# Fifty in place of 38 products of constants ahead of the combination of a mixture of experts

## The diff under test

The count of the products of constants ahead of the combination goes from 38 to 50. Each is one 128x128 weight load and 512 columns in bfloat16. Nothing else is touched.

```diff
                 last.then_inc(s["fin_mm"], 1)

-            keep_clock(2, 38)
+            keep_clock(2, 50)
             for t in range(5):
                 pe.wait_ge(s[f"eo_st{t}"], 16 * ((NE - 1) * expert_stores(t, FIRST_PLACES) + expert_stores(t, PLACES_SP[t])
                                                  + (len(PLACES_ACT) if t >= 3 else 0)))
```

## The program it belongs to

```python
x = x + attention(gated_experts(x, itok))                # parts 1 and 2
z = shared_and_private_experts(x, itok)                  # part 3
scales = softmax(relu(relu(z @ rW1 + rb1) @ rW2 + rb2) @ rW3 + rb3)   # part 4, the router
topk_scales, topk_experts = top_k(scales, 2)
hh = relu(einsum('ebnc,ech->ebnh', dispatched, eW1) + eb1)            # part 5, 8 experts
eout = einsum('ebnh,ehc->ebnc', hh, eW2) + eb2
gathered = where(keep, eout[e_flat, b_idx, pos_c], 0)
x = x + sum(topk_scales * gathered, axis=2)              # the combination
```

## The kernel as it stood

| what | value |
|---|---|
| time, median of 3 runs | 2444.25 us (2439.24 to 2452.64) |
| the profiled execution's own time | 2444.82 us |
| its span | 2443.2 us |
| TensorE (PE) busy | 2355.5 us, 96% of the span |
| VectorE (DVE) busy | 1180.6 us, 48% |
| ScalarE (ACT) busy | 1082.1 us, 44% |
| GpSimd (POOL) busy | 293.1 us, 12% |
| share of the chain that ended last: PE | 86% |
| granted TensorE clock, last of 40 slices | 7 tenths (9 is 90% or more) |

### One profiled run, no edit

How to read it: one execution, slowest core, us unless ns; L and a number is a source line. 1 busy time by engine, 2 the same in 40 slices (tenths; PEclk the granted TensorE clock), 3 DMA queues, 4 the chain that set the end, 5 groups by cost and what they waited for, 6 DMA issues and landing times.

```text
span 2443.2 us, 51787 instructions
## 1 busy us (share of the span) xinstructions
PE 2355.5 (96%) x18964; PEld 1544.5 (63%) x18965; DVE 1180.6 (48%) x2340; ACT 1082.1 (44%) x2082; POOL 293.1 (12%) x466
## 2 busy tenths in 40 slices
PE   6999999998999799999999999999999999989998
PEld 2444688885877544444444888888544444458886
DVE  5553355446889543333332445445444444444443
ACT  3553355443666443333332444433344454446662
POOL 0000000002333000000000111110000000004565
PEclk9999999999999899999999999999999999989997
DMA  3330011102333231121110233342111111012334
GB/s 122 104 103 35 27 53 52 34 18 55 88 95 84 58 129 60 37 72 47 43 43 35 92 116 112 116 145 76 61 52 35 34 34 34 34 52 80 104 98 119
DMA packets 165285, 170.63 MB, mean 70 GB/s; under 512 B 98932, under 2 KB 143348, under 8 KB 156164
## 3 DMA queue, kind: packets, MB, share of 16 engines
q1 hardware_dynamic: 139300, 80.87, 11.3%
q0 software_dynamic: 20720, 72.47, 8.8%
q10 hardware_dynamic: 5104, 15.12, 2.0%
HBM read 107.57 MB, written 51.38 MB: 65 GB/s over the span
## 4 chain that ended last, share of the span: by engine, by line
PE 86%; SPq 4%; ACT 4%; issue 2%; DVE 2%; DMA 2%; POOL 1%; POOLq 0%; DVEq 0%; ACTq 0%
PE ps L731 32%; PE ps L748 25%; PE ps L995 14%; PE ps L1114 4%; PE ps L1126 4%; PE ps L984 3%; SPq L500 2%; SPq L499 2%; DMA arena<-in_x 1%; ACT arena L1300 1%; ACT misc L1301 1%; PE ps L1150 1%; PE ps L1009 1%; SPq L580 1%; PE ps L823 0%
## 5 line engine op out<-in xcount | busy, mean ns | idle before, releaser
L731 PE MATMUL ps<-xh,arena 128*128 (+1 forms) x5376 | 909.1, 312 | 18.2 <-DVE xh L1538 10.3
L748 PE MATMUL ps<-misc,arena 128*128 128x256 f16 (+1 forms) x4128 | 726.0, 312 | 9.1 <-DVE misc L1701 6.0
L731 PEld LDWEIGHTS ps<-xh,arena 128*128 (+1 forms) x5376 | 527.5, 98 | 290.4 <-issue 25.5
L748 PEld LDWEIGHTS ps<-misc,arena 128*128 (+1 forms) x4128 | 401.8, 98 | 224.0 <-issue 7.0
L1705 DVE SCALAR_TENSOR_TENSOR misc<-ps,misc 128x256 f16<-128x256 f32 (+1 forms) x480 | 254.9, 531 | 494.0 <-ACT misc L1227 492.2
L1227 ACT ACTIVATE misc<-ps 128x256 f16<-128x256 f32 (+1 forms) x480 | 225.0, 469 | 527.1 <-PE ps L731 527.1
L995 PE MATMUL ps<-arena 128*128 128x512 f16 x1536 | 337.2, 379 | 0.0
L995 PEld LDWEIGHTS ps<-arena 128*128 128x128 f16 x1536 | 148.0, 98 | 172.9
L1952 DVE TENSOR_TENSOR arena<-misc,arena 128x512 f16<-128x512 f32 x128 | 88.6, 692 | 229.0 <-ACT arena L1361 229.0
L1699 DVE TENSOR_TENSOR arena<-ps,misc 128x256 f32<-128x256 f32 (+1 forms) x208 | 105.2, 506 | 144.0 <-ACT misc L1223 143.0
L1223 ACT ACTIVATE misc<-ps 128x256 f32<-128x256 f32 (+1 forms) x208 | 93.5, 449 | 162.4 <-PE ps L731 162.3
(11 more groups left out here) (248 smaller groups left out, 2136.0 us busy)
## 6 DMA issues: line engine op xcount, KB each, us to landing
wstage<-in_m_w POOLq DMA_DIRECT2D x16, 1024.0 KB, 5.7
parts_d<-misc POOLq DMA_DIRECT2D x64, 256.0 KB, 2.5
arena<-src_d SPq DMA_DIRECT2D x64, 256.0 KB, 3.8
src_d<-misc SPq DMA_DIRECT2D x24, 512.0 KB, 3.1
arena<-parts_d ACTq DMA_DIRECT2D x12, 1024.0 KB, 7.9
wstage<-in_c_wi POOLq DMA_DIRECT2D x6, 1024.0 KB, 5.5
wstage<-in_r_w POOLq DMA_DIRECT2D x5, 1024.0 KB, 5.5
cexp_d<-misc SPq DMA_DIRECT2D x18, 256.0 KB, 2.5
```

The lines of the kernel that those rows point to most:

```text
L731: last = mm(ps[:, bank, col:col + p.n], weight(off, half, g, wp, k * F + f * 128), xh[:, xp, k, ds(start, p.n)], start=(k == 0 and n == 0) ...
L748: last = mm(ps[:, 4 + 2 * half + m, 0:p.n], weight(place[0], half, 2 if p.gated else 1, wp, f * D + m * 128), hid[:, st % 4, hp, 0:p.n], s ...
```

## Measured

The edit hardly moved the run time (-0.19%).

| | before | after |
|---|---|---|
| median of 20 runs | 2447.3 us (2439.24 to 2454.71) | 2442.84 us (2436.22 to 2448.73) |
| ratio of after to before | | 0.9981, 95% interval 0.9972 to 0.9989 |
| span of the profiled execution | 2443.2 us | 2441.2 us |
| PE clock, last of 40 slices | 7 tenths | 9 tenths (90% or more) |

The kernel became faster by 0.19%, about 4.6 us (2447.3 x 0.0019), with an interval of 2.7 to 6.9 us. VectorE, ScalarE, GpSimd and SyncE execute the same instructions in the same order as before, and TensorE's only difference is the count of products of constants.

A forecast was written before the change was run, and what follows sets the result against it. The wait for the last small stores and the half-clock combination bound the end; then VectorE's additions, with output stores pressing. Some 6.5 us less, 2 us taken back, counted as 4.5 us gain (0.2%): 2440 us, range 2434 to 2446.

The forecast's parts named there:

- The 12 products cost nothing: Before the combination: 12 more products take 2.65 us, end at 2415.35 as the stores release TensorE, add nothing to the path.
- The products of the combination halve: In the combination: if the clock holds, products of 64 columns go from 54 ns to about 27 ns each.
- VectorE sets the pace, 6.5 us less: In the combination: VectorE's additions, 0.42 us per tile, make 32 tiles take about 14 us in place of 20.8.
- 2 us given back to the output stores: At the end: 64 output stores, 4.19 MB at 250 GB/s, need 17 us and press; 2 us of the gain taken back.
- A gain in every execution: In the idle time before the combination: the traced clock fall to 0.50 taken as given, for a gain of 4.5 us.
- The strongest way to the other side: Around the combination: products outlast early stores, and VectorE's pace idles TensorE so the clock falls anyway; about 2445 us.

The follow-up runs named there:

- the idle times alone: Own kernel without the network: 64 cycles of 40 products of constants, one of four idle times, 128 short products; these took 3.90 us at 2.4 GHz, 7.01 at 1.2.

## Review

### Why the prediction was right, and where its terms were off

**The main cause.** TensorE stood still for 2.71 us between the products of constants and the combination, waiting for the last small stores. In the trace before, its granted clock fell in this time from 1.00 to 0.50 (2.4 to 1.2 GHz), and the whole combination then ran at half the clock. 12 more products fill the idle time: it is 0.34 us in the trace after, the clock is 1.00 throughout, and the combination takes 11.8 us in place of 21.1 from its first product to the last addition. A mean granted clock of 0.986 or less, the mark of a combination at half clock, was shown by all 11 runs with 26 products (4.96 us of idle time in the trace), by 26 of 44 runs of the kernel before, and by none of 30 runs with 50 products. The kernel became faster by 0.19% (ratio 0.9981, 0.9972 to 0.9989); forecast were 0.2% and 2440 us, and measured were 2442.84, inside the range of 2434 to 2446. The 2440 took 4.5 us off 2444.25, the median of the three runs known then; the 20 runs of the kernel before have 2447.3, so the time came out 2.8 us above the forecast with a gain of the size forecast.

**The 12 products cost nothing: right.** At 0.22 us each they were to end just as the stores release TensorE. In the traces with 26, 38 and 44 products, and in that with the 12 products put behind the wait, a store released TensorE 10.74 to 11.29 us after the first product of constants. With 50 the combination started 11.32 us after it in one trace and 10.81 in another, and neither names a wait for a store: the products end within the spread in which the stores land.

**The products of the combination halve: right.** 192 took 10.40 us before and take 5.76 after, 54 and 30 ns each; 27 ns had been read from short products of the router at full clock, and the 30 ns make 0.36 us for a tile of 12, close to VectorE's 0.35.

**VectorE sets the pace, 6.5 us less: wrong, and too small.** The step held that the combination doesn't halve with its products, since VectorE needs 0.42 us for each of the 32 additions, 14 us in all. From the first product to the last addition it went from 21.09 to 11.81 us, 9.28 less. The step took the length of one addition for the pace: back to back they start every 0.35 us (16 in 5.60 us), since one begins before the one ahead of it has ended. And VectorE held nothing back: TensorE waits nowhere for it in this stretch of the trace after, and in a kernel with no additions at all 128 of the same products took 3.90 us at full clock, the same 30 ns each. How much faster VectorE could go by itself no run shows.

**2 us given back to the output stores: right in size by luck, wrong in its reason.** The tail after the last addition grew from 6.70 to 8.66 us, by 1.96. The forecast blamed the bytes, 4.19 MB at 250 GB/s. With stores of half the bytes the stretch from the first product of the combination to the end took 20.44 us against 20.47: the bytes don't hold it. The trace points to GpSimd, which issues a third of the 64 stores one at a time: 0.59 us each at either size, 21 of them 12.4 us, against 11.2 us for VectorE's 32 additions. In the chain that ended last GpSimd's stores follow one by one on VectorE's additions, and in seven traces the end comes 5.5 to 5.8 us after GpSimd's last. No run moved stores away from GpSimd, so this cause is argued and not shown.

**A gain in every execution: wrong, and this balanced the rest by luck.** The forecast took the fall that the one trace showed for what always happens. With a fallen clock the stage takes 38.88 us and with a held one 31.79: 7.1 us, not 4.5. But in the comparisons of the experiments 18 of 44 runs of the kernel before already show the mean clock of a held one, and those have little to gain: the 12 of them that ran beside the kernel with 50 products have a mean of 2444.6 us, and that one 2443.9. An estimate with that share, 26 / 44 x 7.1 us, gives 4.2 us, and 4.6 (2.7 to 6.9) were measured. The gain of an execution with a fallen clock was forecast too small and the share of such executions too large, and the two errors cancelled. The kernel with 26 products, whose clock fell in every run, shows the whole price: a ratio of 1.0012 to the kernel before, where 50 have 0.9981, a difference of 0.31%, 7.6 us, between two comparisons with intervals of some 0.1% either way.

An idle time of about this length need not cost the clock. A kernel that put the 12 products behind the wait stood still for 2.36 us with the clock at 1.00, and kept it; 9 of its 10 runs have the mean of a held clock. There products of 512 columns followed on the idle time, in the kernel before the combination's of 64, so what follows the idle time counts too; whether in its runs the clock held or came back in the 12 products, the means don't tell. With 44 products the combination followed directly on 1.62 us of idle time, and the traced execution kept the clock, as did half of the 12 runs. The Trainium skill, "TensorE: Matmul & The Clock Gate", section "What's actually happening", says that the window of the monitor behind the clock gate is free-running and isn't reset when a kernel starts, and puts down to this that the point at which the clock rises varies; it doesn't say so of a fall. That 15 of 21 and 11 of 23 runs of one kernel, and not all or none, have the mean of a fallen clock agrees with a moment that varies from run to run; no run here shows the monitor itself. The same section gives two levels only, 1.2 and 2.4 GHz; the trace agrees, with 0.50 and 1.00 and values between them only in windows in which the clock changes.

**The strongest way to the other side** was that the clock falls all the same, because VectorE's pace leaves TensorE idle among the short products. It did not: with 50 products the clock is 1.00 throughout the combination in both traces, TensorE waits nowhere in it, and the stores didn't land early enough for the 12 products to cost more than the spread of some 0.5 us in the traces.

### What to carry to other kernels

Before an idle time of a few microseconds on TensorE is put down as harmless, look at the granted clock behind it and not only at the idle time: in the traced execution 2.7 us of waiting went with 7.1 us lost in the stage. A single trace shows one draw of such a fall; the mean granted clock of each run shows how often it happens, and a forecast needs that share as a factor. When one engine becomes faster, take the pace of the next one from rows in which it runs back to back and not from the length of one instruction, and look at who issues the stores before blaming their bytes.

### What was not expected of the hardware

- Products don't bring the clock back by being there: in the kernel before, the combination's 384 products of 64 columns ran back to back, PE busy 1.00, with the clock at 0.50 from 2415 us to the end. With the idle times alone it came back each time during the products of 512 columns. Once held at 1.00, the same short products kept it for all of the combination (2420.7 to 2432.1 us).
- The clock can fall when TensorE is at work again: with the idle times alone it fell some 1.5 us after 2.84 us of standing still had ended.
- One store of GpSimd takes 0.59 us of its time for 64 KB and for 32 KB.
- Additions of 0.42 us each (128x256 float32, from PSUM) start every 0.35 us on VectorE when they run back to back.
- The fall is not certain at 1.6 to 2.7 us of idle time in the network (26 of 44 runs with 38 products, 6 of 12 with 44), but came in 14 of 16 cycles at 1.75 us and in all 16 at 2.82 us in the kernel with the idle times alone. Where 12 products of 512 columns followed on the idle time (2.36 us in the trace), 9 of 10 runs did not have the mean of a combination at half clock. What makes the difference stays open.
